# Moving the low parts and the sums of h from GpSimd to VectorE in a two-layer graph-attention kernel

## The chip, the cores and the metric

The kernel runs on one NeuronCore of a Trainium2 chip. The metric is the device time of one execution in microseconds; the time before is the median of three runs.

## What is computed

128 graphs of 64 nodes with 768 features. A pre-norm and ReLU, then two layers of gated attention, and a residual:

```python
h = jnp.maximum(_layernorm(x, axis=-1), 0.0)
for l in range(L):                                        # L = 2
    m_left = jnp.einsum('bsh,oh->bso', h, W_left[l])
    m_right = jnp.einsum('bsh,oh->bso', h, W_right[l])
    u_left = jnp.einsum('bih,bjh->bij', h, m_left) / temper
    u_right = jnp.einsum('bih,bjh->bij', h, m_right) / temper
    u = u_left * adj_tri + u_left * diag_mask + u_right * jnp.swapaxes(adj_tri, 1, 2)
    delta_exp_u = jnp.exp(u) * adj
    attention = delta_exp_u / (jnp.sum(delta_exp_u, axis=2, keepdims=True) + 1e-10)
    h_lin = jnp.einsum('bsh,oh->bso', h, W_lin[l]) + b_lin[l]
    ctx = jnp.matmul(attention, h_lin)
    h = jax.nn.relu(_layer_norm(ctx, ln_a[l], ln_b[l]))
return x + h
```

## The kernel before

**Units.** The work is cut into 32 units, 16 groups of eight graphs (512 rows) in layer 0 and the same 16 in layer 1. The order of every engine's instructions is written out by hand in that engine's own `unit(n, layer, par)`; the engines meet through semaphores only, and each engine takes its instructions in program order. Layer 0 stores its rows to `h1_rows` in DRAM, and layer 1 loads them from there.

**Matrix products.** The three weight products of a unit are done by a seven-product (Strassen-Winograd) scheme on halves. Numbers are split in two fp16 parts, a high and a low one, so each product is three matmuls. A unit makes three M products (`m_p1` to `m_p7`, jobs 0 to 2, for left and right weights) and two V products (`v_p1` to `v_p7`, for `W_lin`), and after each M job the scores of it (`scores(n, par, i)`, here sc0, sc1, sc2). The four context tiles of unit n-1 (`context`) stand between the M products of unit n. ScalarE and VectorE combine the seven products: on ScalarE `t1`, `u2`, `u4` (PSUM to `stage`) and `m_high` (the high part of M), on VectorE `c11`, `c22`, `c21` and `m_low` (the low part). `m_p3(n, 1)` waits for `u4(n, 1)`; `scores(n, par, i)` waits for all four `m_low` of job i; `v_p3(n, 0)` waits for `v_u4(n, 0)`, which stands behind the masking (`masked`, `shifted`).

**Preparing h for the next unit.** While unit n runs, h of unit n+1 is made in two pairs of tiles, `r` and `r + 1` with `r = 2(n + 1)`. For a pair: SyncE loads two tiles into `xr` (`load_rows`); in layer 0 VectorE makes the statistics (`x_stats`) and the bias (`x_shift`), GpSimd the inverse root (`x_pow`); ScalarE applies ReLU (`relu`). The pair is cut into four quarters A11, A12, A21, A22, from which four sums S1, S3, S2, S4 are made in place (`h_sum`, fp32 128x384). For each of the eight pieces, ScalarE casts the high part into a ring slot (`h_hi`, line 700), then the low part is the difference (`h_lo`, line 531), then SyncE transposes both parts into `hop` by a DMA (`transpose`, line 352). The pieces come in the order A11, A12, A21, A22, S2, S3, S1, S4. The ring has three slots: the `h_hi` of a piece waits until the transpose of the piece three before it has landed. Before the change `h_lo` and `h_sum` are GpSimd's.

**The waits around the change.** `h_hi(r, S2)` waits for the sum S2, and stands on ScalarE between `u2(n, 1)` and `m_high(1, 11)`, `u4(n, 1)`. On VectorE the layer norm of unit n-1's four context tiles (`c_stats`, `c_center`, `c_affine`, and in layer 1 `c_final`) is spread over unit n. `c_center(2)` writes the z tile that held tile 0, so it waits until SyncE's `store(n-1, 0)` has landed; on SyncE that store stands behind the transposes of A11, A12, A21, A22. `load_rows` for pair `r + 1` stands on SyncE behind the transposes of S1 and S4, and waits until all low parts of pair r are done:

```python
def load_rows(n, layer, j):
    r = 2 * (n + 1) + j
    sp.wait_ge(s_lo, 8 * r)
...
if has_next(n):
    transpose(n, r, S1)
    transpose(n, r, S4)
    load_rows(n, nl, 1)
```

Of the kernel before, what the change touches and what calls it, by code (L numbers as in the profile page):

```python
# [8 lines left out]
ALU = mybir.AluOpType  # L9
# [15 lines left out]
A11, A12, A21, A22, S2, S3, S1, S4 = range(8)  # L25
# [16 lines left out]
def build(nc, x, adj_rows, adj_pairs, w_chunks, b_lin, ln_a, ln_b, out):  # L42
# [13 lines left out]
    with ExitStack() as ctx:  # L56
# [19 lines left out]
        xr = sb("xr", [P, 2, H])  # L76
# [147 lines left out]
        def has_next(n):  # L224
            return not is_unit(n, UNITS - 1)
# [40 lines left out]
        def piece_at(rows, i):  # L266
            t, half = {A11: (0, 0), A12: (0, 1), A21: (1, 0), A22: (1, 1),
                       S2: (0, 0), S3: (1, 0), S1: (1, 1), S4: (0, 1)}[i]
            return rows[:, t, half * HALF:(half + 1) * HALF]

        def pair_rows(r):
            return z if r == 1 else xr


        def piece_count(r, i):
            if r < 2:
                return 4 * r + i + 1 if i < 4 else 2 * i + r + 1
# [218 lines left out]
        def _(pool):  # L496
# [31 lines left out]
            def h_lo(r, i):  # L528
                pool.wait_ge(s_hi, piece_count(r, i))
                to = piece_ring(r, i)  # L530
                nc.gpsimd.tensor_tensor(to[:, 1, :], piece_at(pair_rows(r), i), to[:, 0, :], ALU.subtract  # L531
                                        ).then_inc(s_lo, 1)

            def h_sum(r, i):
                rows = pair_rows(r)
                if i == S1:
                    nc.gpsimd.tensor_tensor(piece_at(rows, S1), piece_at(rows, A21), piece_at(rows, A22), ALU.add
                                            ).then_inc(s_sum, 1)
                elif i == S3:
                    nc.gpsimd.tensor_tensor(piece_at(rows, S3), piece_at(rows, A11), piece_at(rows, A21), ALU.subtract  # L540
                                            ).then_inc(s_sum, 1)
                elif i == S2:
                    pool.wait_ge(s_sum, sum_count(r, S1))
                    nc.gpsimd.tensor_tensor(piece_at(rows, S2), piece_at(rows, S1), piece_at(rows, A11), ALU.subtract
                                            ).then_inc(s_sum, 1)
                else:
                    pool.wait_ge(s_sum, sum_count(r, S2))
                    nc.gpsimd.tensor_tensor(piece_at(rows, S4), piece_at(rows, A12), piece_at(rows, S2), ALU.subtract
                                            ).then_inc(s_sum, 1)

            place = {}

# [9 lines left out]
            def unit(n, layer, par):  # L562
                before, nl, r = has_before(n), next_layer(n, layer), 2 * (n + 1)
                place["pair"] = 0

                def chunk(slot):
                    at = chunk_at(n, slot)
                    if at:
                        weight_sums(*at)

                for slot in (0, 1, 2, 3):
                    chunk(slot)
                tri_mask(n)
                if has_next(n) and nl == 0:
                    x_pow(r, 0)
                    x_pow(r, 1)
                if before:
                    c_pow(n - 1, 0)
                for slot in (5, 6):
                    chunk(slot)  # L580
                if has_next(n):
                    h_lo(r, A11)
                for slot in (7, 8):
                    chunk(slot)
                if has_next(n):
                    h_lo(r, A12)
                if before:
                    c_pow(n - 1, 1)
                if has_next(n):
                    h_lo(r, A21)  # L590
                    h_lo(r, A22)
                    for i in (S1, S3, S2, S4):
                        h_sum(r, i)
                if before:
                    c_pow(n - 1, 2)
                for slot in (11, 12, 13):
                    chunk(slot)
                if has_next(n):
                    h_lo(r, S2)
                chunk(14)  # L600
                if has_next(n):
                    h_lo(r, S3)
                    h_lo(r, S1)
# [4 lines left out]
                if has_next(n):  # L608
                    h_lo(r, S4)
# [6 lines left out]
                if has_next(n):  # L616
                    h_lo(r + 1, A11)
                    h_lo(r + 1, A12)
                if has_next(n):
                    h_lo(r + 1, A21)  # L620
                    h_lo(r + 1, A22)
                    for i in (S1, S3, S2, S4):
                        h_sum(r + 1, i)
                chunk(25)
                if has_next(n):
                    h_lo(r + 1, S2)
                    h_lo(r + 1, S3)
                    h_lo(r + 1, S1)
                    h_lo(r + 1, S4)
                chunk(33)  # L630

            finish(nc.gpsimd.memset(half_pow[:], 0.5))
# [12 lines left out]
            finish(nc.gpsimd.memset(block_ones[S:P, S:P], 1.0))  # L645
            pool.wait_ge(s_lo, 4)
            for i in (S1, S3, S2, S4):
                h_sum(0, i)
            weight_sums(0, 0)
            weight_sums(1, 0)  # L650
            all_units(unit)
# [247 lines left out]
        def _(dve):  # L899
# [13 lines left out]

            place = {}


            def first_sum(i):
                a, b = {S1: (A21, A22), S3: (A11, A21), S2: (S1, A11), S4: (A12, S2)}[i]
# [202 lines left out]
            def unit(n, layer, par):  # L1121
# [4 lines left out]
                def chunk(slot):  # L1126
                    at = chunk_at(n, slot)
                    if at:
                        weight_lo(*at)
# [34 lines left out]
                    c_final(n - 1, bl, 0)  # L1164
                chunk(6)
                chunk(7)
                if before:
                    c_stats(n - 1, 1, ps_c)
                    c_center(n - 1, 1, ps_c)
                chunk(8)  # L1170
                m_low(n, par, 0, 12)
                chunk(9)
                if before:
                    c_affine(n - 1, 1)
                    c_final(n - 1, bl, 1)
                c11(n, 1)
                c21(n, par, 0)
                chunk(10)
                if before:
                    c_stats(n - 1, 2, ps_c)  # L1180
                m_low(n, par, 0, 21)
                if before:
                    c_center(n - 1, 2, ps_c)
                chunk(11)
                if before:
                    c_affine(n - 1, 2)
                    c_final(n - 1, bl, 2)
# [34 lines left out]
                m_low(n, par, 2, 12)  # L1222
                chunk(22)
                v_c11(n, 0)
                c21(n, par, 2)
                v_low(n, 0, 11)
                m_low(n, par, 2, 21)
                v_u2(n, par, 0)
                chunk(25)
                masked(n)  # L1230
                shifted(n)
                chunk(26)
                v_u4(n, par, 0)
                v_c22(n, par, 0)
                edges(n)
                v_low(n, 0, 22)
                v_t1(n, par, 1)
                chunk(29)
                v_c12(n, par, 0)
                chunk(30)  # L1240
                v_c11(n, 1)
                v_low(n, 0, 12)
                v_c21(n, par, 0)
                v_low(n, 1, 11)
                v_low(n, 0, 21)
                v_u2(n, par, 1)
                chunk(33)
                chunk(34)
# [318 lines left out]
```

## Time and profile before

| | before |
|---|---|
| median of 3 runs | 2462.93 us (2460.07 to 2464.01) |
| the profiled execution's own time | 2460.78 us |
| its span | 2459.0 us |
| TensorE busy | 2291.8 us (93%) |
| VectorE busy | 1802.9 us (73%) |
| ScalarE busy | 933.1 us (38%) |
| GpSimd busy | 1022.2 us (42%) |
| mean granted TensorE clock | 0.981 |

A steady unit takes 72.7 to 72.8 us: `m_p1(n, 0)` of units 13 and 14 starts at 1005.61 and 1078.43. Unit 13 (layer 0) and unit 25 (layer 1, from 1920.35) stand for the steady units below. Units 0, 15 and 16 also bring in weights.

### The profile page before, as it was taken

Reading aid. Unit: us, or ns where it says so; the run is one execution under the profiler, and the core shown is the slowest. Engines: PE = TensorE matmul, PEld = TensorE weight load, DVE = VectorE, ACT = ScalarE, POOL = GpSimd, SP = SyncE. Lnnn points to the kernel's source line nnn. Section 1 sums busy time; section 2 is a strip of 40 time slices with the busy share of each in tenths; the row PEclk is TensorE's granted clock in tenths of the full one; section 3 lists DMA queues with packets and bytes.
Section 4 is the critical chain, followed back from the end, with each engine's and each line's share of the span. In section 5 each row is a group of like instructions: output and inputs, shape, how many; then the busy total and the mean of one; then the engine's idle time right before and its main releaser. Section 6 shows DMA issues by size and latency. Waiting matters only on the chain.

```text
span 2459.0 us, 53382 instructions
## 1 busy us (share of the span) xinstructions
PE 2291.8 (93%) x21568; PEld 1804.1 (73%) x21568; DVE 1802.9 (73%) x3294; ACT 933.1 (38%) x1737; POOL 1022.2 (42%) x1056
## 2 busy tenths in 40 slices
PE   3799999999999999999879999999999999999996
PEld 2677777787777777777656777777777777778774
DVE  7677777777777677777776777776777777777776
ACT  4434333433343333334434333334343333333321
POOL 5734434434434443433644443443443443344320
PEclk8899999999999999999989999999999999999998
DMA  7243444334334433344444445444445544554531
GB/s 218 65 97 82 94 91 104 88 99 95 86 88 105 95 93 97 84 87 109 117 116 123 117 110 123 116 115 101 115 117 125 127 101 103 126 110 117 123 78 58
DMA packets 471190, 259.09 MB, mean 105 GB/s; under 512 B 416416, under 2 KB 420512, under 8 KB 470944
## 3 DMA queue, kind: packets, MB, share of 16 engines
q1 hardware_dynamic: 470944, 255.68, 42.8%
q8 instruction: 170, 2.79, 0.5%
q14 instruction: 76, 0.62, 0.1%
HBM read 104.60 MB, written 50.33 MB: 63 GB/s over the span
## 4 chain that ended last, share of the span: by engine, by line
PE 53%; DVE 27%; issue 7%; DMA 4%; ACT 4%; POOL 3%; SPq 2%; DVEq 0%; ACTq 0%; POOLq 0%
PE ps_a L1312 6%; PE ps_a L1316 6%; PE ps_a L1314 6%; PE ps_a L1326 3%; DVE m_lo L970 3%; PE ps_a L1330 3%; PE ps_a L1328 3%; DVE c_bn L1076 3%; PE ps_b L1312 2%; PE ps_b L1316 2%; PE ps_b L1314 2%; DVE z L1109 2%; DMA hop<-ring 2%; DVE z L1096 2%; PE ps_s L1427 2%
## 5 line engine op out<-in xcount | busy, mean ns | idle before, releaser
L531 POOL TENSOR_TENSOR ring<-xr,ring 128x384 f16<-128x384 f32 x496 | 484.2, 989 | 666.6 <-ACT ring L700 666.4
L1312 PE MATMUL ps_a<-hop,w_hi 128*128 128x256 f16 x2304 | 636.0, 276 | 51.4 <-DVE w_lo L903 21.6
L1314 PE MATMUL ps_a<-hop,w_hi 128*128 128x256 f16 x2304 | 635.7, 276 | 0.0
L1316 PE MATMUL ps_a<-hop,w_lo 128*128 128x256 f16 x2304 | 635.4, 276 | 0.0
L970 DVE TENSOR_TENSOR m_lo<-stage,m_hi 128x512 f16<-128x512 f32 x288 | 247.0, 858 | 163.7 <-ACT m_hi L741 163.7
L741 ACT ACTIVATE m_hi<-stage 128x512 f16<-128x512 f32 x288 | 180.7, 628 | 427.9 <-DVE stage L961 267.4
L1312 PE MATMUL ps_b<-hop,w_hi 128*128 128x256 f16 x1152 | 314.0, 273 | 0.0
L1314 PE MATMUL ps_b<-hop,w_hi 128*128 128x256 f16 x1152 | 314.0, 273 | 0.0
L1316 PE MATMUL ps_b<-hop,w_lo 128*128 128x256 f16 x1152 | 314.0, 273 | 0.0
L1312 PEld LDWEIGHTS ps_a<-hop,w_hi 128*128 128x128 f16 x2304 | 228.1, 99 | 96.5 <-issue 33.8
L700 ACT ACTIVATE ring<-xr 128x384 f16<-128x384 f32 x499 | 252.3, 512 | 95.3 <-DMA hop<-ring 94.9
L1326 PE MATMUL ps_a<-wv_hi,hop 128*128 128x384 f16 x768 | 252.2, 328 | 27.1 <-DVE stage L999 21.3
L1314 PEld LDWEIGHTS ps_a<-hop,w_hi 128*128 128x128 f16 x2304 | 228.1, 99 | 38.6 <-issue 0.2
L1328 PE MATMUL ps_a<-wv_lo,hop 128*128 128x384 f16 x768 | 251.7, 328 | 0.0
L1330 PE MATMUL ps_a<-wv_hi,hop 128*128 128x384 f16 x768 | 251.6, 328 | 0.0
L1316 PEld LDWEIGHTS ps_a<-hop,w_lo 128*128 128x128 f16 x2304 | 228.2, 99 | 28.9
L559 POOL TENSOR_TENSOR mask<-mask,tri 128x512 f32<-128x512 f32 x32 | 40.9, 1278 | 421.1 <-DMA mask<-adj_rows 421.1
L1427 PE MATMUL ps_s<-hop,m_hi 128*128 128x64 f16 x1536 | 149.2, 195 | 66.7 <-DVE m_lo L970 66.7
L1427 PEld LDWEIGHTS ps_s<-hop,m_hi 128*128 128x128 f16 x1536 | 137.9, 99 | 82.0 <-DVE m_lo L970 80.2
L1109 DVE SCALAR_TENSOR_TENSOR z<-z,c_scale,b_bc 128x768 f32<-128x768 f32 x128 | 148.6, 1161 | 14.3
L1076 DVE BATCH_NORM_STATS2 c_bn<-ps_c 128x6 f32<-128x384 f32 x252 | 128.5, 550 | 41.4 <-PE ps_c L1446 39.4
L1312 PE MATMUL ps_d<-hop,w_hi 128*128 128x256 f16 x576 | 157.2, 273 | 0.0
(173 smaller groups left out, 5168.8 us busy)
## 6 DMA issues: line engine op xcount, KB each, us to landing
h_rows<-z SPq DMA_DIRECT2D x64, 384.0 KB, 3.1
xr<-h_rows SPq DMA_DIRECT2D x64, 384.0 KB, 3.8
res<-x_rows SPq DMA_DIRECT2D x64, 384.0 KB, 4.4
out<-z SPq DMA_DIRECT2D x64, 384.0 KB, 3.0
xr<-x_rows SPq DMA_DIRECT2D x62, 384.0 KB, 3.9
mask<-adj_rows SPq DMA_DIRECT2D x32, 256.0 KB, 2.7
hop<-ring SPq DMA_TRANSPOSE x501, 2.8
res<-w_chunks SPq DMA_DIRECT2D x12, 384.0 KB, 4.9
```

Source lines behind the costliest of these rows:

```text
L531: nc.gpsimd.tensor_tensor(to[:, 1, :], piece_at(pair_rows(r), i), to[:, 0, :], ALU.subtract).then_inc(s_lo, 1)
L700: nc.scalar.activation(piece_ring(r, i)[:, 0, :], piece_at(pair_rows(r), i), ACT.Copy).then_inc(s_hi, 1)
L970: nc.vector.tensor_tensor(m_at(m_lo, c), m_part(stage[:, slot_of(c), :]), m_at(m_hi, c), ALU.subtract).then_inc(s_m_lo, 1)
L1076: nc.vector.bn_stats(c_bn[:, i % 2, h, :], banks[:, h, 0:HALF]).then_inc(s_c_bn, 1)
L1109: nc.vector.scalar_tensor_tensor(z[:, i % 2, :], z[:, i % 2, :], c_scale[:, i:i + 1], b_bc[:], ALU.mult, ALU.add).then_inc(s_z2, 1)
L1312: nc.tensor.matmul(to, w_hi[:, w, k, at], h[:, k, :], start=(fresh and oo == 0 and k == 0), stop=False, skip_group_check=True)
L1314: nc.tensor.matmul(to, w_hi[:, w, k, at], h[:, HK + k, :], start=False, stop=False, skip_group_check=True)
L1316: ins = nc.tensor.matmul(to, w_lo[:, w, k, at], h[:, k, :], start=False, stop=(k == HK - 1), skip_group_check=True)
L1326: nc.tensor.matmul(to, h[:, k, at], wv_hi[:, w, k, :], start=(fresh and k == 0), stop=False, skip_group_check=True)
L1328: nc.tensor.matmul(to, h[:, k, at], wv_lo[:, w, k, :], start=False, stop=False, skip_group_check=True)
L1330: ins = nc.tensor.matmul(to, h[:, HK + k, at], wv_hi[:, w, k, :], start=False, stop=(k == HK - 1), skip_group_check=True)
L1427: nc.tensor.matmul(to, hi, h[:, o % HK, at], start=(o == 0 and blk == 0 and q == 0), stop=False, skip_group_check=True)
```

## The change

VectorE takes over `h_lo` and `h_sum` of every unit with a next one (31 units: 16 low parts and 8 sums in each); its `unit` calls them one or two at a time between its other steps. GpSimd keeps the triangular mask, the roots (`x_pow`, `c_pow`), the weights' sums and the four sums of the very first pair (`first_sum`). Operands, tiles, semaphores and counts stay as they are.

```diff
 # GpSimd, unit()
-                if has_next(n):
-                    h_lo(r, A11)
...
-                if has_next(n):
-                    h_lo(r, A21)
-                    h_lo(r, A22)
-                    for i in (S1, S3, S2, S4):
-                        h_sum(r, i)
...
 # VectorE
+            def h_lo(r, i):
+                dve.wait_ge(s_hi, piece_count(r, i))
+                to = piece_ring(r, i)
+                nc.vector.tensor_tensor(to[:, 1, :], piece_at(pair_rows(r), i), to[:, 0, :], ALU.subtract
+                                        ).then_inc(s_lo, 1)
...
 # VectorE, unit()
                 chunk(7)
+                if prep:
+                    h_lo(r, A11)
                 if before:
                     c_stats(n - 1, 1, ps_c)
                     c_center(n - 1, 1, ps_c)
                 chunk(8)
                 m_low(n, par, 0, 12)
+                if prep:
+                    h_lo(r, A12)
                 chunk(9)
                 if before:
                     c_affine(n - 1, 1)
                     c_final(n - 1, bl, 1)
+                if prep:
+                    h_lo(r, A21)
                 c11(n, 1)
                 c21(n, par, 0)
+                if prep:
+                    h_lo(r, A22)
                 chunk(10)
                 if before:
                     c_stats(n - 1, 2, ps_c)
                 m_low(n, par, 0, 21)
                 if before:
                     c_center(n - 1, 2, ps_c)
+                if prep:
+                    h_sum(r, S1)
+                    h_sum(r, S3)
                 chunk(11)
                 if before:
                     c_affine(n - 1, 2)
                     c_final(n - 1, bl, 2)
+                if prep:
+                    h_sum(r, S2)
+                    h_sum(r, S4)
...
                 m_low(n, par, 1, 22)
+                if prep:
+                    h_lo(r, S2)
...
                     c_center(n - 1, 3, ps_c)
+                if prep:
+                    h_lo(r, S3)
...
                     c_final(n - 1, bl, 3)
+                if prep:
+                    h_lo(r, S1)
...
                 m_low(n, par, 1, 21)
+                if prep:
+                    h_lo(r, S4)
                 chunk(18)
                 place["pair"] = 1
                 if stats:
                     x_stats(r + 1, 0)
                     x_stats(r + 1, 1)
...
                 v_t1(n, par, 0)
+                if prep:
+                    h_lo(r + 1, A11)
...
                 v_u2(n, par, 0)
+                if prep:
+                    h_sum(r + 1, S1)
+                    h_sum(r + 1, S3)
                 chunk(25)
                 masked(n)
                 shifted(n)
                 chunk(26)
                 v_u4(n, par, 0)
+                if prep:
+                    h_sum(r + 1, S2)
+                    h_sum(r + 1, S4)
```

How the rows of VectorE stand at two places of a layer-0 unit. First place: the third context tile. In the order before, on VectorE, from the centring of context tile 2 (`z<-ps_c`) to the low parts of job 1:

```order
L1096 SCALAR_TENSOR_TENSOR z<-ps_c,c_mv,a_bc 128x768
L1103 TENSOR_SCALAR c_den<-c_sd 128x1
L1106 RECIPROCAL c_scale<-c_den 128x1
L1109 SCALAR_TENSOR_TENSOR z<-z,c_scale,b_bc 128x768
L970 TENSOR_TENSOR m_lo<-stage,m_hi 128x8x64
L955 SCALAR_TENSOR_TENSOR stage<-ps_b,stage 128x512
L970 TENSOR_TENSOR m_lo<-stage,m_hi 128x8x64
```

The same stretch of VectorE in the order of the changed kernel (`xr<-xr` are the sums, `ring<-xr,ring` a low part):

```order
L1075 SCALAR_TENSOR_TENSOR z<-ps_c,c_mv,a_bc 128x768
L881 TENSOR_TENSOR xr<-xr 128x384
L884 TENSOR_TENSOR xr<-xr 128x384
L1082 TENSOR_SCALAR c_den<-c_sd 128x1
L1085 RECIPROCAL c_scale<-c_den 128x1
L1088 SCALAR_TENSOR_TENSOR z<-z,c_scale,b_bc 128x768
L888 TENSOR_TENSOR xr<-xr 128x384
L892 TENSOR_TENSOR xr<-xr 128x384
L949 TENSOR_TENSOR m_lo<-stage,m_hi 128x8x64
L934 SCALAR_TENSOR_TENSOR stage<-ps_b,stage 128x512
L949 TENSOR_TENSOR m_lo<-stage,m_hi 128x8x64
L875 TENSOR_TENSOR ring<-xr,ring 128x384
```

The sums S1 and S3 now stand behind the centring of tile 2, and S2 and S4 behind its affine step as well.

Second place: the end of the first pair. In the order before, on VectorE, from the affine step of context tile 3 to the statistics of the next pair:

```order
L1109 SCALAR_TENSOR_TENSOR z<-z,c_scale,b_bc 128x768
L949 SCALAR_TENSOR_TENSOR stage<-ps_d,stage 128x512
L961 SCALAR_TENSOR_TENSOR stage<-ps_b,stage 128x512
L970 TENSOR_TENSOR m_lo<-stage,m_hi 128x8x64
L932 BN_STATS x_bn<-xr 128x6 x2
```

The same stretch of VectorE in the changed kernel:

```order
L1088 SCALAR_TENSOR_TENSOR z<-z,c_scale,b_bc 128x768
L875 TENSOR_TENSOR ring<-xr,ring 128x384
L928 SCALAR_TENSOR_TENSOR stage<-ps_d,stage 128x512
L940 SCALAR_TENSOR_TENSOR stage<-ps_b,stage 128x512
L949 TENSOR_TENSOR m_lo<-stage,m_hi 128x8x64
L875 TENSOR_TENSOR ring<-xr,ring 128x384
L911 BN_STATS x_bn<-xr 128x6 x2
```

The low part of S1 now stands behind tile 3's affine step, and that of S4, the last of its pair, behind the last `m_low` of job 1 and directly ahead of the statistics.

## Rows read from the trace of the kernel before

**Rows 1.** The page, section 1: engine, busy us (share), instructions

```profile
PE 2291.8 (93%) x21568; PEld 1804.1 (73%) x21568; DVE 1802.9 (73%) x3294; ACT 933.1 (38%) x1737; POOL 1022.2 (42%) x1056
```

**Rows 2.** Groups by line: busy us, mean ns of one, idle before

```profile
L531 POOL TENSOR_TENSOR ring<-xr,ring 128x384 f16<-128x384 f32 x496 | 484.2, 989 | 666.6 <-ACT ring L700 666.4
...
L921 DVE TENSOR_TENSOR z<-z 128x384 f32<-128x384 f32 x4 | 5.1, 1319 | 0.0
```

**Rows 3.** Timeline of PE, unit 13: start, us, [idle before <-releaser]

```profile
1034.23 0.20 PE L1427 MATMUL ps_s<-hop,m_hi 128*128 128x64 f16 x1 [0.53 <-DVE m_lo L970]
...
1040.55 0.27 PE L1312 MATMUL ps_a<-hop,w_hi 128*128 128x256 f16 x1
...
1064.03 0.20 PE L1427 MATMUL ps_s<-hop,m_hi 128*128 128x64 f16 x1 [0.35 <-DVE m_lo L970]
...
1069.21 0.34 PE L1326 MATMUL ps_a<-wv_hi,hop 128*128 128x384 f16 x1 [0.68 <-DVE stage L999]
```

**Rows 4.** Timeline of DVE, unit 13

```profile
1011.32 0.56 DVE L1033 TENSOR_TENSOR v_lo<-stage,v_hi 128x384 f16<-128x384 f32 x1
1011.79 0.55 DVE L1020 SCALAR_TENSOR_TENSOR mask<-ps_a,blin_bc 128x384 f32<-128x384 f32 x1
...
1024.78 1.40 DVE L970 TENSOR_TENSOR m_lo<-stage,m_hi 128x512 f16<-128x512 f32 x1
...
1031.98 1.01 DVE L1076 BATCH_NORM_STATS2 c_bn<-ps_c 128x6 f32<-128x384 f32 x2
...
1033.15 1.02 DVE L970 TENSOR_TENSOR m_lo<-stage,m_hi 128x512 f16<-128x512 f32 x1
1035.91 1.02 DVE L1096 SCALAR_TENSOR_TENSOR z<-ps_c,c_mv,a_bc 128x768 f32<-128x768 f32 x1 [1.74 <-DMA h_rows<-z]
...
1048.03 0.69 DVE L970 TENSOR_TENSOR m_lo<-stage,m_hi 128x512 f16<-128x512 f32 x1 [0.69 <-ACT m_hi L741]
1051.23 1.02 DVE L932 BATCH_NORM_STATS2 x_bn<-xr 128x6 f32<-128x384 f32 x2 [2.51 <-DMA xr<-x_rows]
```

**Rows 5.** Timeline of SyncE's queue, unit 13, each asked for by itself

```profile
1031.55 0.57 SPq L382 DMA_DIRECT2D h_rows<-z  x1
...
1047.75 0.57 SPq L339 DMA_DIRECT2D xr<-x_rows  x1
...
1059.14 1.22 SPq L352 DMA_TRANSPOSE hop<-ring  x1
```

**Rows 6.** DMA issued at 1031.55: KB, us to landing

```profile
h_rows<-z SPq DMA_DIRECT2D x1, 384.0 KB, 4.3
```

**Rows 7.** Timeline of ACT, unit 13

```profile
1034.70 0.52 ACT L700 ACTIVATE ring<-xr 128x384 f16<-128x384 f32 x1
1035.84 0.63 ACT L741 ACTIVATE m_hi<-stage 128x512 f16<-128x512 f32 x1 [0.63 <-PE ps_s L1431]
1037.87 0.60 ACT L724 ACTIVATE stage<-ps_a 128x512 f32<-128x512 f32 x1 [1.39 <-PE ps_a L1316]
...
1055.08 1.95 ACT L678 ACTIVATE xr<-xr,x_bias,x_scale 128x768 f32<-128x768 f32 x2 [0.49 <-DVE x_bias L943]
```

**Rows 8.** Timelines of unit 25: PE twice, SyncE's queue, ACT

```profile
1949.57 0.20 PE L1427 MATMUL ps_s<-hop,m_hi 128*128 128x64 f16 x1 [1.59 <-DVE m_lo L970]
...
1955.89 0.27 PE L1312 MATMUL ps_a<-hop,w_hi 128*128 128x256 f16 x1
...
1961.69 0.45 SPq L339 DMA_DIRECT2D xr<-h_rows  x1
...
1969.83 1.57 ACT L682 ACTIVATE xr<-xr 128x768 f32<-128x768 f32 x2
```

**Rows 9.** DMA issued at 1945.41: KB, us to landing

```profile
out<-z SPq DMA_DIRECT2D x1, 384.0 KB, 3.0
```

**Rows 10.** Windows: PE, PEld, DVE, ACT, POOL busy, PEclk, DMA, GB/s

```profile
1235.00:1238.00 3.00, 0.08 (x1) 0.00 (x0) 2.80 (x5) 1.11 (x3) 0.97 (x1) 1.00 0.55 102
1238.00:1241.00 3.00, 2.90 (x10) 1.38 (x11) 0.04 (x1) 0.00 (x0) 0.00 (x0) 0.50 0.76 169
```

More of the change, by code:

```diff
@@ L526, in x_pow, with first_sum @@
                                         ).then_inc(s_x_scale, 1)
[L528 to L549, printed above, removed]
+            def first_sum(i):
+                a, b = {S1: (A21, A22), S3: (A11, A21), S2: (S1, A11), S4: (A12, S2)}[i]
+                if i in (S2, S4):
+                    pool.wait_ge(s_sum, 1 if i == S2 else 3)
+                nc.gpsimd.tensor_tensor(piece_at(xr, i), piece_at(xr, a), piece_at(xr, b),
+                                        ALU.add if i == S1 else ALU.subtract).then_inc(s_sum, 1)
             place = {}
@@ L580, in unit @@
                     chunk(slot)
-                if has_next(n):
-                    h_lo(r, A11)
                 for slot in (7, 8):
                     chunk(slot)
-                if has_next(n):
-                    h_lo(r, A12)
                 if before:
                     c_pow(n - 1, 1)
-                if has_next(n):
-                    h_lo(r, A21)
-                    h_lo(r, A22)
-                    for i in (S1, S3, S2, S4):
-                        h_sum(r, i)
                 if before:
@@ L597, in unit @@
                     chunk(slot)
-                if has_next(n):
-                    h_lo(r, S2)
                 chunk(14)
-                if has_next(n):
-                    h_lo(r, S3)
-                    h_lo(r, S1)
                 if before:
@@ L607, in unit @@
                     chunk(slot)
-                if has_next(n):
-                    h_lo(r, S4)
                 for slot in (18, 19, 20):
@@ L615, in unit @@
                     x_pow(r + 1, 1)
[L616 to L623, printed above, removed]
-                chunk(25)
[L625 to L629, printed above, removed]
+                chunk(25)
                 chunk(33)
@@ L647, in _ @@
             for i in (S1, S3, S2, S4):
-                h_sum(0, i)
+                first_sum(i)
             weight_sums(0, 0)
@@ L914, in _, with h_sum @@
             place = {}
+            def h_lo(r, i):
[3 more added lines that the diff above has]
+                                        ).then_inc(s_lo, 1)
+            def h_sum(r, i):
+                rows = pair_rows(r)
+                if i == S1:
+                    nc.vector.tensor_tensor(piece_at(rows, S1), piece_at(rows, A21), piece_at(rows, A22), ALU.add
+                                            ).then_inc(s_sum, 1)
+                elif i == S3:
+                    nc.vector.tensor_tensor(piece_at(rows, S3), piece_at(rows, A11), piece_at(rows, A21), ALU.subtract
+                                            ).then_inc(s_sum, 1)
+                elif i == S2:
+                    dve.wait_ge(s_sum, sum_count(r, S1))
+                    nc.vector.tensor_tensor(piece_at(rows, S2), piece_at(rows, S1), piece_at(rows, A11), ALU.subtract
+                                            ).then_inc(s_sum, 1)
+                else:
+                    dve.wait_ge(s_sum, sum_count(r, S2))
+                    nc.vector.tensor_tensor(piece_at(rows, S4), piece_at(rows, A12), piece_at(rows, S2), ALU.subtract
+                                            ).then_inc(s_sum, 1)
             def first_sum(i):
@@ L1220, in unit @@
                 v_t1(n, par, 0)
+                if prep:
+                    h_lo(r + 1, A11)
                 chunk(21)
                 m_low(n, par, 2, 12)
+                if prep:
+                    h_lo(r + 1, A12)
                 chunk(22)
                 v_c11(n, 0)
+                if prep:
+                    h_lo(r + 1, A21)
                 c21(n, par, 2)
@@ L1227, in unit @@
                 m_low(n, par, 2, 21)
+                if prep:
+                    h_lo(r + 1, A22)
                 v_u2(n, par, 0)
+                if prep:
+                    h_sum(r + 1, S1)
+                    h_sum(r + 1, S3)
                 chunk(25)
@@ L1233, in unit @@
                 v_u4(n, par, 0)
+                if prep:
+                    h_sum(r + 1, S2)
+                    h_sum(r + 1, S4)
                 v_c22(n, par, 0)
                 edges(n)
+                if prep:
+                    h_lo(r + 1, S2)
                 v_low(n, 0, 22)
@@ L1239, in unit @@
                 v_c12(n, par, 0)
+                if prep:
+                    h_lo(r + 1, S3)
                 chunk(30)
@@ L1243, in unit @@
                 v_c21(n, par, 0)
+                if prep:
+                    h_lo(r + 1, S1)
                 v_low(n, 1, 11)
                 v_low(n, 0, 21)
+                if prep:
+                    h_lo(r + 1, S4)
                 v_u2(n, par, 1)
```

## The prediction

> **What bounds the kernel now.** I read the page's busy times first: TensorE is busy for 2291.8 of 2459.0 us, VectorE for 1802.9, GpSimd for 1022.2 [rows 1]. So the kernel is bound by TensorE, and VectorE idles for (2459.0 - 1802.9) / 32 = 20.5 us a unit. Next the timeline of TensorE in a steady unit, because the little idle time it has names what it waits for. In unit 13 it stops at three places of this excerpt, each time for VectorE [rows 3]: the scores of job 0 (sc0, at 1034.23, 0.53 idle), sc2 (1064.03, 0.35) and `v_p3` (1069.21, 0.68); `m_p3(1)` at 1040.55 does not wait. In layer 1 sc0 waits longer, 1.59 us [rows 8]. What the reader is to see: TensorE has no spare time, so whatever delays an instruction that it waits for by more than that instruction's slack is lost for good. What counts is therefore not whether VectorE has 20 idle microseconds, but whether low parts and sums still come in time when they wait in VectorE's program order.
>
> **The added work.** 24 operations a unit (16 `h_lo`, 8 `h_sum`). On GpSimd a low part takes 989 ns [rows 2]. On VectorE the nearest row is `v_lo`, the same form: 0.56 us, the next instruction starting 0.47 later [rows 4]. I take 0.47 for each of the 24: 11.3 us a unit, inside the 20.5 idle. A sum has two fp32 inputs; its nearest row is VectorE's own first sums, 1319 ns [rows 2], but GpSimd ran sums at that time. I take 0.47 for sums too, since the widths are the same and GpSimd will be idle, and keep 1.32 as the upper end.
>
> **What it gives back.** Where a VectorE instruction with two SBUF inputs runs beside one of GpSimd, it is long: `m_low` takes 1.40 at 1024.78 and 1.02 at 1033.15, against 0.69 at 1048.03 [rows 4]. With GpSimd idle I take 0.69 throughout. The page "SBUF — State Buffer" of the Trainium skill, section "Who interferes with whom", has the rule for this (two SBUF inputs on VectorE contend with GpSimd's reads), and "GPSIMD Engine Reference", section "4.1 Engine selection", puts such elementwise work on VectorE, since GpSimd is about 2x slower; by these two alone the change would be a gain. That is the first rival below.
>
> **Layer 0, unit 13, step by step** (times as in the trace; + is against before).
>
> 1. *sc0.* Ahead of `m_low(0,21)` stand four low parts: 4 x 0.47 = 1.9 us. Given back are 0.7 (1.40 to 0.69), 0.4 on the affine step beside it (taken like the 0.38 between 1.40 and 1.02) and 0.3 (1.02 to 0.69). So its end and sc0 move by +0.5.
> 2. *The store.* The low part of A22 stands just ahead of `c_stats(2)`, which moves from 1031.98 [rows 4] to 1031.98 + 1.9 - 1.1 = 1032.8, so it ends at 1032.9. Its transpose takes 1.22 of SyncE's queue [rows 5] and the store of tile 0 follows: 1034.15, before 1031.55 [rows 5]. It lands 4.3 us later [rows 6]. `c_center(2)`, which already waits for it (1.74 idle at 1035.91) [rows 4], starts at 1038.5: +2.6.
> 3. *The sum S2.* Behind it VectorE now has in its order: centring 0.94, S1 and S3 0.94, the affine step with its two small ones 1.3, S2 0.56. S2 is ready at 1042.3. On GpSimd it was ready before 1034.70, when ScalarE cast its high part [rows 7].
> 4. *ScalarE is held up.* The cast (0.52), `m_high(1,11)` (0.63) and `u4(1)` (0.60) [rows 7] stand in this order, and end at 1043.9. `m_p3(1)` needs `u4(1)` and ran at 1040.55 [rows 3]. TensorE loses 3.4 us.
> 5. *The last low part.* From `u4(1)` VectorE goes on in order: `c22` 0.7, `m_high` on ScalarE and `m_low(1,22)` 1.35, low part of S2 0.5, statistics and centring of tile 3 2.3, low part of S3 0.5, `m_low(1,12)` 0.6, affine 1.4, low part of S1 0.5, `c11` and `c21` 1.2, `m_high` and `m_low(1,21)` 1.35, low part of S4 0.55: 1043.95 + 10.95 = 1054.9. Before, `m_low(1,21)` ran at 1048.03 and the low part of S4 was not behind it.
> 6. *The load.* SyncE transposes S4 (1.3) and then loads the next pair: 1056.25, before 1047.75 [rows 5], +8.5. VectorE's statistics wait for it, with everything behind them in its order: before there were 2.51 us of idle time at 1051.23 [rows 4], now some 5. That wait ends at 1059.7, and ReLU, before at 1055.08 [rows 7], comes 8.5 later.
> 7. *sc2.* ReLU, high part, low part and transpose of A11, high part of A22, `m_high` and `m_low(2,21)`, sc2 is one chain, which now waits nowhere else. The low part of A11 costs 0.2 more (its place in VectorE's order), `m_low` gives back 0.3. sc2: +8.4.
> 8. *`v_p3`.* Of its wait of 0.68 (with the overlap of neighbouring matmuls, 0.84) some 0.75 goes, as no sum of GpSimd runs beside `shifted`.
>
> Layer 0: +8.4 - 0.75 = **+7.7 us a unit**. The low parts at the end of the unit (S3, S1, S4 of the second pair) I cost at nothing: `v_u2(1)`, the next that TensorE needs, has about 0.5 us of slack and gets 0.2 later. If that cover goes, each costs its 0.47.
>
> **Layer 1, unit 25**, has no statistics but a fourth step per tile (`c_final`, some 1.0). sc0 comes 0.7 earlier than 1949.57, as its chain had more contention (1.59 idle) [rows 8]. The store of tile 0 is issued at 1948.3 and lands in 3.0 [rows 9]: centring at 1951.3, then 0.94 + 0.94 + 1.3 + 1.1 + 0.56 for S2, which is 1956.2, and `u4(1)` at 1957.95, against 1955.89 for `m_p3(1)` [rows 8]: +2.1. By the same steps as above, `c_final` included, sc1 is at +3.6, the low part of S4 at 1969.8, the load at 1971.1 (before 1961.69) [rows 8]. It lands 3.8 later, and ReLU starts at 1974.9, before 1969.83 [rows 8]: +5.1. sc2 had 0.25 of slack, and `m_low` gives 0.1 back there; `v_p3` gives back 0.55. **+4.2 us a unit.**
>
> **The sum.** 14 steady units of layer 0 (1 to 14) x 7.7 = 108; 14 of layer 1 (17 to 30) x 4.2 = 59; for units 0, 15 and 16, where weights are brought in and VectorE is loaded more, I take the mean of 6 each: 18. That is 185 us. For the clock (last rival) I add 10. Against the profiled execution's own time 2460.78 (span 2459.0): 2460.8 + 195 = 2656 us. That execution is 0.1% under the median of 2462.93, which changes nothing here.
>
> **Rivals.**
>
> - *Faster: contention was the cost.* If the load and S2 came in time after all, only the relief would be left: in layer 1 0.7 at sc0 and 0.55 at `v_p3`, in layer 0 0.75 less 0.5. 14 x 1.25 + 14 x 0.25 = 21 us: 2440. For it speaks that all waits of TensorE in a steady unit are on VectorE and most lie beside GpSimd's work. Against it: it needs S2 to be ready by 1039.4, so that `u4(1)` is in time for `m_p3(1)`: 2.9 us sooner than step 3 has it. It decides the other way only where the store's 4.3 us were under 1.5, and even then the load of step 6 would still be late. Chance 0.06, and 0.03 for a draw.
> - *Slower, but only by the queue.* If S2 is late and the load is not (the waits overlap with idle time that I have counted as busy), a unit loses 1 to 3 us: 28 x 2 + 10 = 66, so 2527. For it: TensorE's delay in step 4 gives the later steps slack that I may have underrated. Chance 0.14.
> - *The chain above.* 2656, its own range 2570 to 2740. Chance 0.70.
> - *The clock falls in every unit.* Around 1235 TensorE stood still for 3 us (0.08 busy), and in the next 3 us its granted clock was 0.50, that is 1.2 GHz instead of 2.4 [rows 10]. The stalls forecast at `m_p3(1)` are 2.9 in layer 0 and 2.7 in layer 1, so near the first. One fall over 3 us costs 1.5 us of matmul time, at most 3 if it lasts twice as long. In the sum I have a third of 28 units, with a third of it hidden: 10 us. In every unit and unhidden it would be 28 x 3 = 84 us more: about 2740. Chance 0.07.
>
> The same mechanism has a rule in the Trainium skill that speaks against the change: "TensorE: Matmul & The Clock Gate", in its paragraph on engine queue depths, calls ScalarE and VectorE strict FIFOs. Only with that does the 2.51 us wait for a load become a wait of everything behind it; were VectorE able to pass over a waiting instruction, the time would be the first rival's 2440.
>
> **Range and chances.** The low end 2520 is about the second rival's time, and under half of both layers' prices (14 x 2.5 + 14 x 1.3 + 7 = 60); the high end 2740 takes the clock's full price or sums of 1.32 us (3 x 0.85 more ahead of S2, 28 times: 71). Left out are the first rival and the draw (0.09), and about half of the second (0.07) and of the last (0.03). Slower by over 0.2% (5 us, about what a measurement of this kernel can tell from no change): 0.70 + 0.14 + 0.07 = 0.91. Within: 0.03. Faster: 0.06.
>
> **What would show it.** In the profile after: VectorE's low parts and sums near 0.56 us and `m_low` near 0.7; GpSimd near 10% busy; TensorE idle at `m_p3(1)` for ScalarE's `u4`; SyncE's load of the second pair some 8 us later in the unit; VectorE idle at `x_stats` for the load's DMA; units of about 80 us in layer 0 and 77 in layer 1. It is wrong if S2's high part is cast without a wait, if the load is issued before 1050 on unit 13's scale, or if layer 1 loses more than layer 0.

## The result and the profile after

The changed kernel takes 2662.7 us (median of 4 runs, 2661.03 to 2666.91) against 2462.6 (a fourth run of the kernel before is counted in): a ratio of 1.082, 95% interval 1.080 to 1.083. It is slower by 200 us; 2656 was forecast. The spans are 2459.0 before and 2662.1 after, 203.1 apart, and all steps below are against spans.

The page of the changed kernel, busy times and groups by line (busy us, mean ns of one, idle time ahead of them):

```profile
PE 2346.1 (88%) x21568; PEld 1812.7 (68%) x21568; DVE 1991.1 (75%) x4038; ACT 939.5 (35%) x1737; POOL 254.6 (10%) x312
...
L949 DVE TENSOR_TENSOR m_lo<-stage,m_hi 128x512 f16<-128x512 f32 x288 | 202.1, 702 | 198.1 <-ACT m_hi L697 198.0
...
L875 DVE TENSOR_TENSOR ring<-xr,ring 128x384 f16<-128x384 f32 x496 | 278.7, 562 | 0.0
```

VectorE is busy for only 188 us more, 75% of the span against 73% before [rows 1]: by its busy share nobody would call it the bound. A low part takes 562 ns there, 989 on GpSimd [rows 2]. The work itself is cheap and fast, as forecast. What costs is in the waits (who waits for whom: us in total, times, longest):

```profile
ACT ring L656 <- DVE xr L888: 220.4, 61, 9.0
...
PE ps_s L1450 <- DVE m_lo L949: 126.5, 84, 10.9
...
DVE x_bn L911 <- DMA xr<-x_rows: 87.8, 23, 7.7
...
PE ps_a L1335 <- ACT stage L680: 67.7, 45, 4.3
...
PE ps_b L1335 <- DVE stage L934: 34.8, 14, 4.4
```

The `ring` row is new: ScalarE's high part waits for the sum S2 (line 888), up to 9.0 us. The row of line 680 is its price on TensorE: `m_p3(1)` waits for `u4`. The `x_bn` row (31.0 us before) and the row of `ps_b` are the late load of the second pair and what it costs at `m_p4(2)` (`c22`, line 934); both of these occur in layer 0 only. TensorE's longest wait in total is the row of `ps_s`, the scores for `m_low`. The same row in the profile before:

```profile
PE ps_s L1427 <- DVE m_lo L970: 66.7, 42, 10.3
```

It has grown by 60 us. On average over the steady units, TensorE waits there 3.1 us a unit in layer 0 (0.7 before) and 3.0 in layer 1 (1.7 before), 1.7 of it at sc2 in either layer. So the late load costs at sc2 too, in layer 1 as well, where ReLU waits for it directly.

The stretch of unit 13 (it starts at 1102.48 now, at 1005.61 before, so 96.87 is to be taken off for the scale of before). VectorE:

```profile
1130.80 0.64 DVE L949 TENSOR_TENSOR m_lo<-stage,m_hi 128x512 f16<-128x512 f32 x1
1134.46 1.02 DVE L1075 SCALAR_TENSOR_TENSOR z<-ps_c,c_mv,a_bc 128x768 f32<-128x768 f32 x1 [3.03 <-DMA h_rows<-z]
...
1137.72 0.55 DVE L888 TENSOR_TENSOR xr<-xr 128x384 f32<-128x384 f32 x1
...
1150.32 0.55 DVE L875 TENSOR_TENSOR ring<-xr,ring 128x384 f16<-128x384 f32 x1
1156.70 1.02 DVE L911 BATCH_NORM_STATS2 x_bn<-xr 128x6 f32<-128x384 f32 x2 [5.83 <-DMA xr<-x_rows]
```

ScalarE in the same unit:

```profile
1138.37 0.52 ACT L656 ACTIVATE ring<-xr 128x384 f16<-128x384 f32 x1 [6.30 <-DVE xr L888]
1138.80 0.61 ACT L697 ACTIVATE m_hi<-stage 128x512 f16<-128x512 f32 x1
1139.32 0.58 ACT L680 ACTIVATE stage<-ps_a 128x512 f32<-128x512 f32 x1
...
1161.18 1.95 ACT L634 ACTIVATE xr<-xr,x_bias,x_scale 128x768 f32<-128x768 f32 x2 [6.49 <-DVE x_bias L922]
```

TensorE, at sc0, `m_p3(1)`, `m_p4(2)` and sc2:

```profile
1131.49 0.20 PE L1450 MATMUL ps_s<-hop,m_hi 128*128 128x64 f16 x1 [0.91 <-DVE m_lo L949]
...
1139.95 0.28 PE L1335 MATMUL ps_a<-hop,w_hi 128*128 128x256 f16 x1 [1.98 <-ACT stage L680]
...
1162.34 0.28 PE L1335 MATMUL ps_b<-hop,w_hi 128*128 128x256 f16 x1 [3.46 <-DVE stage L934]
...
1170.00 0.20 PE L1450 MATMUL ps_s<-hop,m_hi 128*128 128x64 f16 x1 [0.92 <-DVE m_lo L949]
```

SyncE's queue, the store of tile 0 and the load of the second pair:

```profile
1131.74 0.57 SPq L382 DMA_DIRECT2D h_rows<-z  x1
...
1152.22 0.57 SPq L339 DMA_DIRECT2D xr<-x_rows  x1
```

The first chain reads from VectorE's 3.03 us of waiting for a store, through S2 at 1137.72, the high part at 1138.37 and `u4` at 1139.32, to TensorE's 1.98. The second reads from the low part of S4 at 1150.32, through the load at 1152.22 and VectorE's 5.83 of waiting for it, to TensorE's 3.46. VectorE, which has 24 operations more, stands idle for 8.9 us in these two places alone, with work behind it that TensorE needs: while it waits for the load until 1156.70, ScalarE has long finished what `m_low(2,11)` needs (1152.70) and what `c22(2)` needs (1154.69), and they run at 1160.39 and 1161.59.

Layer 1, unit 25 (2086.60 to 2166.17), VectorE and then TensorE:

```profile
2119.67 1.02 DVE L1075 SCALAR_TENSOR_TENSOR z<-ps_c,c_mv,a_bc 128x768 f32<-128x768 f32 x1 [4.65 <-DMA out<-z]
```

```profile
2126.22 0.39 PE L1335 MATMUL ps_a<-hop,w_hi 128*128 128x256 f16 x1 [4.33 <-ACT stage L680]
```

Unit 25 is the worst of its layer. The next unit, at the same two places, is like most others:

```profile
2197.22 1.02 DVE L1075 SCALAR_TENSOR_TENSOR z<-ps_c,c_mv,a_bc 128x768 f32<-128x768 f32 x1 [2.64 <-DMA out<-z]
```

```profile
2203.78 0.28 PE L1335 MATMUL ps_a<-hop,w_hi 128*128 128x256 f16 x1 [2.67 <-ACT stage L680]
```

### The profile page after: what moved, and what is told of

Its sections match the earlier page's. It is cut to its first block, busy times and chain, and to the rows that moved or that the text cites. A ratio compares the mean times of both kernels' runs of the same rounds, so it can differ in the third digit from the quotient of the medians.

```text
span 2662.1 us, 53382 instructions
## 1 busy us (share of the span) xinstructions
PE 2346.1 (88%) x21568; PEld 1812.7 (68%) x21568; DVE 1991.1 (75%) x4038; ACT 939.5 (35%) x1737; POOL 254.6 (10%) x312
## 4 chain that ended last, share of the span: by engine, by line
DVE 42%; PE 24%; DMA 13%; issue 8%; ACT 7%; SPq 4%; POOL 2%; DVEq 0%; ACTq 0%; POOLq 0%
DVE ring L875 5%; DVE z L1075 4%; DVE m_lo L949 4%; DMA hop<-ring 4%; DVE z L1088 4%; SPq L352 4%; ACT m_hi L697 3%; PE ps_a L1349 3%; PE ps_a L1351 3%; PE ps_a L1353 3%; DVE c_bn L1055 3%; DMA xr<-x_rows 3%; DMA xr<-h_rows 2%; DVE x_bn L911 2%; DMA out<-z 2%
## 5 line engine op out<-in xcount | busy, mean ns | idle before, releaser
L1335 PE MATMUL ps_a<-hop,w_hi 128*128 128x256 f16 x2304 | 641.6, 278 | 113.6 <-ACT stage L680 67.7
L656 ACT ACTIVATE ring<-xr 128x384 f16<-128x384 f32 x499 | 253.5, 514 | 378.7 <-DVE xr L888 220.4
L949 DVE TENSOR_TENSOR m_lo<-stage,m_hi 128x512 f16<-128x512 f32 x288 | 202.1, 702 | 198.1 <-ACT m_hi L697 198.0
L1335 PE MATMUL ps_b<-hop,w_hi 128*128 128x256 f16 x1152 | 317.2, 275 | 34.8 <-DVE stage L934 34.8
L1337 PE MATMUL ps_b<-hop,w_hi 128*128 128x256 f16 x1152 | 317.2, 275 | 0.0
L875 DVE TENSOR_TENSOR ring<-xr,ring 128x384 f16<-128x384 f32 x496 | 278.7, 562 | 0.0
L1349 PE MATMUL ps_a<-wv_hi,hop 128*128 128x384 f16 x768 | 256.4, 334 | 17.8 <-DVE stage L978 6.5
L1353 PE MATMUL ps_a<-wv_hi,hop 128*128 128x384 f16 x768 | 254.9, 332 | 0.0
L1075 DVE SCALAR_TENSOR_TENSOR z<-ps_c,c_mv,a_bc 128x768 f32<-128x768 f32 x126 | 128.3, 1018 | 92.9 <-DMA h_rows<-z 41.6
L540 POOL TENSOR_TENSOR c_sd<-c_mv,half_pow 128x1 f32<-128x1 f32 x128 | 80.5, 629 | 855.3 <-DVE c_mv L1058 855.3
L1335 PE MATMUL ps_d<-hop,w_hi 128*128 128x256 f16 x576 | 159.4, 277 | 0.0
L1337 PE MATMUL ps_d<-hop,w_hi 128*128 128x256 f16 x576 | 159.0, 276 | 0.0
```

The costliest lines, as they stand in the source:

```text
L656: nc.scalar.activation(piece_ring(r, i)[:, 0, :], piece_at(pair_rows(r), i), ACT.Copy).then_inc(s_hi, 1)
L875: nc.vector.tensor_tensor(to[:, 1, :], piece_at(pair_rows(r), i), to[:, 0, :], ALU.subtract).then_inc(s_lo, 1)
L949: nc.vector.tensor_tensor(m_at(m_lo, c), m_part(stage[:, slot_of(c), :]), m_at(m_hi, c), ALU.subtract).then_inc(s_m_lo, 1)
L1075: nc.vector.scalar_tensor_tensor(rows, banks[:, :, 0:HALF], c_mv[:, i, 0:1], a_bc[:].rearrange("p (a f) -> p a f", a=2), ALU.subtract, ALU ...
L1335: nc.tensor.matmul(to, w_hi[:, w, k, at], h[:, k, :], start=(fresh and oo == 0 and k == 0), stop=False, skip_group_check=True)
L1337: nc.tensor.matmul(to, w_hi[:, w, k, at], h[:, HK + k, :], start=False, stop=False, skip_group_check=True)
```

## The experiments

Every kernel is compared with the kernel before on the same chip. The first one edits the changed kernel, at the sums' place:

```diff
                 m_low(n, par, 0, 21)
+                if prep:
+                    for i in (S1, S3, S2, S4):
+                        h_sum(r, i)
                 if before:
                     c_center(n - 1, 2, ps_c)
-                if prep:
-                    h_sum(r, S1)
-                    h_sum(r, S3)
...
-                if prep:
-                    h_sum(r, S2)
-                    h_sum(r, S4)
```

> The changed kernel with one thing moved: the four sums of the first pair stand on VectorE directly behind m_low(0,21), ahead of the centring of context tile 2, so no longer behind the wait for the store of tile 0. Theory (two chains: late sums hold up ScalarE at m_p3(1), and the late low part of S4 delays the load of the next pair): the stall at m_p3(1) goes (2.1 us in unit 13, 4.5 in unit 25), the load stays about 4 to 5 us late, so about 2560 us (2540 to 2590), some 100 under the changed kernel. Rival (VectorE is merely too full: the same 24 operations are in its order, so nothing changes): 2655 to 2665. Rival (only the sums matter): back to 2460 to 2480.

Measured: 2583.0 us, ratio 1.052 (1.049 to 1.055). Moving four instructions a few places forward, on the same engine, gives back 80 us of 200. Neither rival holds. Its waits:

```profile
DVE x_bn L911 <- DMA xr<-x_rows: 84.1, 23, 6.0
ACT ring L656 <- DVE xr L888: 48.7, 59, 1.5
PE ps_b L1332 <- DVE stage L934: 27.1, 14, 3.4
...
PE ps_a L1332 <- ACT stage L680: 4.2, 14, 0.3
```

The first chain is gone (220.4 to 48.7 on ScalarE, 67.7 to 4.2 on TensorE); the second stands almost untouched (87.8 and 84.1). So there are two chains, and the second starts by itself. TensorE's waits for `m_low` did not go with the first: 14 units of layer 1 still take 1064.9 us (1020.0 before), and it waits there 4.3 us a unit at the scores, at sc1 and sc2.

The second run gives the sums back to GpSimd:

```diff
 # GpSimd, h_sum
                 if i == S1:
+                    pool.wait_ge(s_lo, piece_count(r, A22))
...
 # VectorE, unit()
-                if prep:
-                    h_sum(r, S1)
-                    h_sum(r, S3)
```

> VectorE makes the 16 low parts of a unit at the places of the changed kernel; the 8 sums are GpSimd's again, which waits for the low part of A22 first. Theory: S2 is ready in time for ScalarE (no stall at m_p3(1)), but the low part of S4 still stands behind m_low(1,21), so the load of the second pair is issued 2.5 to 5 us late: about 3 us a unit in layer 0 and 1.5 in layer 1, 2535 us (2500 to 2575). Rival (occupancy of VectorE, 16 of 24 operations): two thirds of the 200 us, 2595.

Measured: 2600.6 us, ratio 1.057 (1.056 to 1.059). The theory's range missed it, and the rival's 2595 fits. TensorE waits for `u4` at line 1345 for 4.6 us in all (the first chain is absent, as expected), but the price a unit is 5.8 us in layer 0 and 3.8 in layer 1, twice what I had. By the starts of `m_p1`, unit 1 to unit 15 takes 1097.6 us (1015.9 before) and unit 17 to 31 takes 1073.4 (1020.0). sc0 of unit 13 comes 1.2 us later than before in its unit, as the four low parts stand ahead, with less relief than in the changed kernel: `m_low` takes 788 ns on average here and 702 there, with the sums on GpSimd again; the load comes 4.9 later, where I had 2.5.

The third has the sums on VectorE and the low parts on GpSimd:

```diff
 # VectorE, h_sum
                 if i == S1:
+                    dve.wait_ge(s_lo, piece_count(r, A22))
...
 # VectorE, unit()
                 chunk(7)
-                if prep:
-                    h_lo(r, A11)
```

> VectorE makes the 8 sums of a unit at the places of the changed kernel, GpSimd the 16 low parts as before. Theory: the store of tile 0 is issued as early as before, so S2 is ready near 1039.7 on unit 13's scale and m_p3(1) is late by 1 us at most; little else moves: 2475 us (2455 to 2500). Rival (occupancy, 8 of 24 operations): one third of the 200 us, 2530. Rival (the sums' place behind the centring is what costs, whoever makes the low parts): 100 us or more over before, 2560.

Measured: 2470.7 us, ratio 1.004 (1.003 to 1.005). As the theory has it. SyncE issues the store of tile 0 as early as before, 26.0 us into a unit of layer 0 (median of units 2 to 14), against 28.6 in the changed kernel. So the wait in front of the sums is short here, and VectorE's low parts are what makes it long. The place behind the centring is not free even so: the last run below has the same work with the sums ahead of it and is 43 us faster.

The fourth adds idle work to the kernel before:

```diff
+            def h_lo(r, i):
+                ones = block_ones[:].unsqueeze(1).broadcast_to([P, 3, P])
+                wait(dve, s_spare, place.get("spare", 0))
+                place["spare"] = place.get("spare", 0) + 1
+                nc.vector.tensor_tensor(spare[:], ones, ones, ALU.subtract, saturate=False).then_inc(s_spare, 1)
+            h_sum = h_lo
```

> The kernel before, GpSimd doing all its work, with 24 operations a unit added on VectorE at the places where the changed kernel has low parts and sums; they subtract a constant from itself over 128x384 and write it to a spare tile that nobody reads, and wait for no other engine. This is occupancy alone, with GpSimd's contention kept. Theory (order and waits cost, not the 11 us): VectorE's idle time takes them, 2480 us (2465 to 2510). Rival (VectorE merely too full): most of the 200 us, 2600 or more.

Measured: 2736.1 us, ratio 1.113 (1.111 to 1.114). Here my theory fell: work that nobody waits for costs more than the whole change. The group of the added operations, on VectorE:

```profile
L922 DVE TENSOR_TENSOR spare<-block_ones 128x384 fp8e4<-128x384 f32 x744 | 634.4, 853 | 4.3
```

They take 853 ns instead of 0.56 us; GpSimd still works beside them, and its own low parts take 1089 ns instead of 989. I had kept the contention and counted none of it. The stalls of TensorE lie elsewhere than in the changed kernel, at sc0 and `v_p3`. The next run has the same number of operations in a form with one SBUF input:

```diff
-                nc.vector.tensor_tensor(spare[:], ones, ones, ALU.subtract, saturate=False).then_inc(s_spare, 1)
+                nc.vector.bn_stats(spare[:], ones).then_inc(s_spare, 1)
```

> The kernel before with 24 added VectorE operations a unit at the same places as in the run dummies, but statistics over 128x384 (0.55 us, one SBUF input that is a constant, six numbers written to a spare tile that nobody reads), which should not contend with GpSimd. In the run dummies each added operation took 853 ns and the stalls lay at sc0 (3.75 and 4.73 us a unit), v_p3 and v_p5(1), other places than in the changed kernel. Theory (much of dummies was contention on top of occupancy): 24 x 0.47 alone costs 2 to 5 us a unit, 2460 + 110 = 2570 us (2520 to 2620), with the stalls still at sc0 and v_p3, not at m_p3(1) and m_p4(2). Rival (occupancy alone is the whole of the change's loss): 2650 or more. Rival (VectorE's idle time takes it all): 2480 or less.

Measured: 2564.1 us, ratio 1.042 (1.040 to 1.043), as expected. The form alone makes 172 us of difference:

```profile
L922 DVE BATCH_NORM_STATS2 spare<-block_ones 128x6 f32<-128x384 f32 x744 | 411.2, 553 | 4.3
```

The page "SBUF — State Buffer" of the Trainium skill, section "Who interferes with whom", says that a VectorE instruction with two SBUF inputs contends with GpSimd's reads and one with a single input does not; 853 against 553 ns agrees. And 102 us remain: 11.3 us a unit in front of `m_low` are not free just because VectorE idles for 20 us a unit. TensorE stands at sc0 for 1.7 us a unit in layer 0 and 3.4 in layer 1. In the changed kernel it is 0.9 in both: the freed GpSimd gives `m_low` 156 ns a time back there (858 ns in the page of before, 702 after). That this relief is the reason is likely; no run separates it.

The next two take the second chain apart, both on top of sums_early. First by order alone:

```diff
                 m_low(n, par, 1, 11)
+                if prep:
+                    h_lo(r, S2)
                 c22(n, par, 1)
                 m_low(n, par, 1, 22)
-                if prep:
-                    h_lo(r, S2)
...
                 m_low(n, par, 1, 12)
+                if prep:
+                    h_lo(r, S4)
...
                 m_low(n, par, 1, 21)
-                if prep:
-                    h_lo(r, S4)
```

(S3 and S1 likewise stand a step sooner, on either side of `c_stats(3)`.)

> The run sums_early (2583) with the low parts of S2, S3, S1, S4 of the first pair each one or two steps sooner in VectorE's order, that of S4 behind m_low(1,12) instead of behind m_low(1,21). Operations and engine are the same. Theory: the load of the next pair comes 2 to 4 us sooner in a unit, and the stalls at m_p4(2) (2.1) and sc2 (1.8) of layer 0 shrink by that: 30 to 55 us less, 2540 us (2520 to 2560). Rival (VectorE merely too full): 2575 to 2590.

Measured: 2504.5 us, ratio 1.018 (1.016 to 1.019). That is 79 us less than sums_early, more than forecast (the range ended at 2520). VectorE's waits for the load:

```profile
DVE x_bn L911 <- DMA xr<-x_rows: 25.1, 17, 2.6
```

They fall from 84.1 to 25.1, and layer 0 is nearly back at its old length (1021.8 us for 14 units; 1015.9 before). All 24 operations are still VectorE's. In layer 1 14 units take 1057.4 against 1020.0: unit 25 shows why, at sc1, where TensorE waits for the last `m_low` of job 1 behind `c_final` and four low parts:

```profile
1999.15 0.24 PE L1448 MATMUL ps_s<-hop,m_hi 128*128 128x64 f16 x1 [4.03 <-DVE m_lo L949]
```

This rest is VectorE's occupancy, in front of one instruction. So the 200 us of the change fall roughly into three parts: 80 for the place of the sums, 79 for the place of four low parts (63 of them in layer 0), and 42 that order has not given back, 37 of them in layer 1. Then, in sums_early, the same four low parts go back to GpSimd:

```diff
 # GpSimd
+            def h_lo(r, i):
+                if i == S2:
+                    pool.wait_ge(s_lo, piece_count(r, A22))
+                pool.wait_ge(s_hi, piece_count(r, i))
...
 # GpSimd, unit()
+                if has_next(n):
+                    h_lo(r, S2)
```

> The run sums_early (2583) with the low parts of S2, S3, S1, S4 of the first pair given back to GpSimd at the places of the kernel before; 20 of the 24 operations stay on VectorE. Theory: the load is no longer behind VectorE's order, so m_p4(2) does not stall and sc2 by under 1 us; sc1 of layer 1 (2.1 us) loses its 4 operations: some 4 us less a unit in layer 0 and 2.5 in layer 1, 2490 us (2470 to 2515). Rival (occupancy in proportion, 4 of 24): 2583 - 20 = 2563.

Measured: 2459.4 us, ratio 0.999 (0.998 to 1.000): no difference from the kernel before, better than the 2490 expected and outside its range. With S2 and the last four low parts of the first pair in time, twenty of the 24 operations on VectorE break even, though they are not free, as the next run shows. The wait at sc1 in layer 1 falls from 2.2 us a unit in s4_early to 0.6.

Last, what these runs point to: low parts on GpSimd, sums on VectorE ahead of the wait for the store, where VectorE idled anyway [rows 4].

> All low parts on GpSimd as before; the 8 sums on VectorE, those of the first pair directly behind m_low(0,21), ahead of the centring of tile 2. Against sums_only (2471), whose stalls were m_p3(1) 0.45 and sc2 1.39 in layer 0. Theory: S2 and with it the load come on time, both stalls go, and the relief from contention (v_p3's 0.8 and 0.66, sc0's 1.1 of layer 1) is left: about 1 us a unit under the kernel before, 2440 us (2425 to 2455). Rival (no place for sums on VectorE is better than GpSimd): 2460 to 2471.

Measured: 2427.7 us, ratio 0.986 (0.985 to 0.988), the fastest of all, 43 us under sums_only, from which it differs by the place of four instructions. VectorE in unit 13 of this kernel:

```profile
1023.69 0.64 DVE L990 TENSOR_TENSOR m_lo<-stage,m_hi 128x512 f16<-128x512 f32 x1
1024.24 0.55 DVE L922 TENSOR_TENSOR xr<-xr 128x384 f32<-128x384 f32 x1
1024.71 0.55 DVE L925 TENSOR_TENSOR xr<-xr 128x384 f32<-128x384 f32 x1
1025.18 0.55 DVE L929 TENSOR_TENSOR xr<-xr 128x384 f32<-128x384 f32 x1
1025.77 0.56 DVE L933 TENSOR_TENSOR xr<-xr 128x384 f32<-128x384 f32 x1
1026.70 1.02 DVE L1116 SCALAR_TENSOR_TENSOR z<-ps_c,c_mv,a_bc 128x768 f32<-128x768 f32 x1 [0.38 <-DMA h_rows<-z]
```

The 1.74 us that VectorE waited for the store before [rows 4] are filled with the sums; 0.38 are left. `m_low` takes 0.64 here where it took 1.02 before, as no sum of GpSimd runs beside it.

From last_lows_pool this kernel differs by twelve low parts a unit, which GpSimd makes here and VectorE there. There `m_low` was even shorter (701 ns on average, 809 here), and yet that kernel is 32 us slower. So those twelve cost more on VectorE than they relieve; TensorE's waits for `m_low` are 74.5 us there and 52.4 here.

## Why the prediction came out, step by step

The time was right within 7 us and the mechanism held, but several terms were off and offset each other, so that the closeness is partly luck. One reason is that I read the terms from single units: in the time of one store, units 13 and 25 turned out not to be typical. Where it matters, the average over the 14 steady units of a layer stands below beside the single unit.

- **Durations and relief (held).** 0.56 us for low parts (562 ns) and, of the range 0.56 to 1.32, the low end for sums (0.55 and 0.56 in unit 13). `m_low` went to 702 ns. sc0 of unit 13 moved by +0.4 within its unit (28.62 to 29.01 us from the start) against +0.5; in layer 1 by -0.8 on average against -0.7.
- **The store (steps 2 and 3: its landing mis-sized in layer 0).** The issue held: over units 2 to 14 it moved from 25.95 to 28.58 us into the unit (medians), +2.6 as forecast. But I took 4.3 us to landing from unit 13 [rows 6], and the median of these units is 2.7 both before and after; unit 12 of the kernel before shows it, and so does unit 13 of the changed kernel:

```profile
h_rows<-z SPq DMA_DIRECT2D x1, 384.0 KB, 2.7
```

  So the centring of unit 13 started at 1037.59 on the old scale and not at 1038.5, although its store was issued at 1034.87 and not at 1034.15. In layer 1 the 3.0 taken is the median before and after. Unit 25 after the change is the exception, the only one of 14 over 3.6:

```profile
out<-z SPq DMA_DIRECT2D x1, 384.0 KB, 5.0
```

- **`m_p3(1)` (step 4: too dear in layer 0, right in layer 1).** In unit 13 it started 37.47 us into the unit, before 34.94. On average it moved from 34.9 to 37.0, +2.1 against the +3.4 forecast: the step was over-sized by the store's landing. In layer 1 it moved from 35.5 to 37.9, +2.3 against +2.1; unit 25, at 39.63, is the latest of all.
- **The load (steps 5 and 6).** 49.75 us into unit 13, before 42.14: +7.6 against +8.5; the average over layer 0 is +8.7. VectorE waited 5.83 against "some 5". In layer 1 it is +10.2 on average against +9.4, and ReLU +6.0 against +5.1.
- **sc2 (step 7).** On average +8.1 against +8.4 in layer 0, and +6.1 against +4.7 in layer 1, the term that missed by most.
- **`v_p3` (step 8).** From sc2 to the unit's end layer 0 takes 14.5 us, before 14.4: the relief of 0.75 did not show. It was there, but the granted clock took it back, as the item on the clock shows.
- **The sum.** 14 units of layer 0: 1130.4 - 1015.9 = 114.5 us, forecast 108. 14 of layer 1: 1102.1 - 1020.0 = 82.1, forecast 59. Units 0, 15 and 16: -1.5, +3.4 and +4.9, together 6.8, forecast 18. That is 203.4 of 203.1. The 23 us missing in layer 1 and the 6 in layer 0 were made up, but for 8, by the 11 too many here and the 10 set apart for the clock. That they met is luck.
- **The clock (sized too small).** I had a fall in a third of the steady units and 10 us for it. The granted clock was at 0.50 (1.2 GHz instead of 2.4) for 174 us of the span after and 91 before. In the steady units it never was before, and in 22 of the 28 it was after: for 2.7 us a unit on average in layer 0 and 3.2 in layer 1. One stretch, after 3.46 us of standstill at `m_p4(2)`, beside the stretch just before:

```profile
1139.90:1163.00 23.10, 19.08 (x198) 15.93 (x199) 13.49 (x33) 7.22 (x12) 2.02 (x3) 1.00 0.41 104
1163.50:1166.90 3.40, 3.40 (x15) 1.98 (x14) 3.22 (x7) 1.86 (x5) 0.00 (x0) 0.50 0.09 19
```

  It is a part of the unit prices above, not beside them: 83 us more at 1.2 GHz cost at most half of that, 41 us, 1.3 us a unit in layer 0 and 1.6 in layer 1. That is about as much as layer 1 missed its forecast by (5.9 us a unit against 4.2). In one stretch the runs show the price. From sc2 to the end of a layer-0 unit the clock is low for 1.22 us on average in the changed kernel, 0.49 in sums_early and none in s4_early, and the stretch takes 14.50, 14.19 and 14.00 us: half of the low time, within 0.11. Elsewhere no run separates the clock from the waits before it, so its whole cost stays open. TensorE's busy time rose by 54 us for the same matmuls, 13 more than the clock can explain.
- **The rivals.** "Faster, contention was the cost" comes nearest to last_lows_pool, where S2 and the load are in time with 20 of the 24 operations on VectorE: no gain, so the 21 us of relief forecast are eaten by occupancy. The relief is a real term, but it shows only with the low parts left on GpSimd: 34 us in sums_early_lows_pool. "Slower, but only by the queue" had the late load costing nothing; s4_early shows 79 us for it. "The clock falls in every unit" came near in how often (22 of 28), but its 84 us are twice the 41 that the clock can have cost. What I did not have as a rival was plain occupancy: dummies_bn puts 102 us on it with GpSimd still busy.
- **FIFO order.** The rule that the prediction quotes from the Trainium skill ("TensorE: Matmul & The Clock Gate", engine queue depths), that VectorE takes its instructions strictly in order, fits every run: VectorE stood still for 5.83 us at the load with `m_low(2,11)` and `c22(2)` behind it, whose inputs were ready some 4.0 and 2.0 us before the load landed, and three of the runs changed nothing but order.

## What to carry to other kernels

When work moves to an engine that takes its instructions in order, compare its new place with the waits around it, not its duration with the engine's idle time: the idle time of before is mostly the inside of such waits, and what stands behind a wait is late by all of it. Follow each moved piece to the next DMA that it releases, and check what that DMA's landing holds up; here four sums a few rows forward were worth 80 us, and four low parts one or two steps sooner 79. The work itself is not free either: 24 operations of 0.55 us a unit, which fit into the idle 20 us, cost 102 us. Put moved work ahead of the wait, where the engine would idle: that turned the costliest place of this change into the fastest kernel of the study.

## What the hardware showed unexpectedly

- The same store (384 KB, DRAM from `z`) took 2.7 us from issue to landing in most units of layer 0 and 3.0 in most of layer 1, but 4.6 and 5.0 in single ones. Why is open. The wait that hangs on it moved `m_p3(1)` of unit 25 by 2 us against the other units of its layer; a time read from one unit can be the exception.
- 744 operations that nobody reads cost 277 us when they have two SBUF inputs (853 ns each) and 102 us when they have one (553 ns each), with GpSimd busy beside them in both.
